# Four kinds of tile turned by a product with the identity instead of TensorE's transpose mode

**Trace summary.** One profiled execution on the slowest core, in us unless ns is written; L12 is line 12 of the kernel. 1 busy time (PEld: TensorE's weight loads), 2 busy tenths in 40 slices (PEclk: granted clock), 3 DMA queues, 4 the chain that ended last, 5 costly groups with the idle time before them and its releaser, 6 DMA issues.

```text
span 3021.0 us, 34963 instructions
## 1 busy us (share of the span) xinstructions
PE 1682.7 (56%) x7207; PEld 1305.8 (43%) x7207; DVE 2137.4 (71%) x4286; ACT 520.6 (17%) x1857; POOL 2093.0 (69%) x2109
## 2 busy tenths in 40 slices
PE   0001101144427887888888885554598576666663
PEld 0000000144414555666666663443355375566663
DVE  6499988998886887999999995555643364545442
ACT  0001100233312221122222211000343201111111
POOL 7777777477765774776666634776577777777776
PEclk9999995555555665555555555555665587777776
DMA  8812221477732443111111111222122200000000
GB/s 61 76 38 64 43 57 24 113 159 154 148 74 54 94 91 73 23 27 26 26 26 26 25 22 30 38 39 37 27 46 46 47 15 14 15 15 15 16 16 10
DMA packets 408368, 147.24 MB, mean 49 GB/s; under 512 B 326006, under 2 KB 382217, under 8 KB 408296
## 3 DMA queue, kind: packets, MB, share of 16 engines
q1 hardware_dynamic: 301024, 63.98, 11.0%
q0 software_dynamic: 62720, 39.11, 8.8%
q10 hardware_dynamic: 44552, 43.40, 6.9%
HBM read 67.42 MB, written 66.20 MB: 44 GB/s over the span
## 4 chain that ended last, share of the span: by engine, by line
DVE 36%; issue 27%; POOL 22%; DMA 4%; PE 4%; ACT 2%; another core or an unknown queue 2%; DVEq 1%; POOLq 1%; ACTq 0%; SPq 0%
POOL row L609 14%; POOL out L623 7%; DVE late L1810 5%; DVE early L1447 4%; DVE msg L1820 3%; DVE early L1448 3%; DMA row<-states,win 2%; DVE early L1873 2%; DVE late L1793 2%; DVE early L1711 1%; DVE msg L1817 1%; PE bank L795 1%; DMA row<-edge_x,win 1%; DVE late L1800 1%
## 5 line engine op out<-in xcount | busy, mean ns | idle before, releaser
L609 POOL DMA_INDIRECT row<-states,win x784 | 780.2, 995 | 318.8 <-issue 218.1
L641 POOL DMA_INDIRECT row<-in_x,win x392 | 392.5, 1001 | 126.1 <-issue 114.3
L937 PE MATMUL bank<-late,zs 128*128 128x128 f32 x1568 | 278.3, 360 | 214.6 <-DVE msg L1883 188.3
L937 PEld LDWEIGHTS bank<-late,zs 128*128 128x128 f32 x1568 | 270.5, 273 | 226.2 <-issue 226.2
L1711 DVE TENSOR_TENSOR_SCAN early<-flag,early,bank 32x512 f32<-32x512 f32 x192 | 241.2, 1256 | 150.7 <-DMA flag<-cont_d 66.8
L623 POOL DMA_INDIRECT out<-early,win_p x196 | 260.6, 1330 | 73.9 <-issue 57.7
L1873 DVE TENSOR_TENSOR early<-row,kept_g 128x2048 f32<-128x2048 f32 x49 | 112.6, 2298 | 270.2 <-DMA row<-states,win 270.2
L727 PE MATMUL bank<-ident,early 128*128 128x128 f32 x116 | 38.5, 445 | 433.4 <-DVEq L1461 375.4
L609 POOL DMA_INDIRECT row<-edge_x,win x196 | 208.6, 1064 | 91.1 <-issue 51.5
L623 POOL DMA_INDIRECT out<-row,win_p x196 | 205.1, 1047 | 89.8 <-issue 57.2
L609 POOL DMA_INDIRECT row<-res_g,win x196 | 209.1, 1067 | 66.3 <-issue 54.0
(11 more groups left out here) (370 smaller groups left out, 3719.5 us busy)
## 6 DMA issues: line engine op xcount, KB each, us to landing
flag<-cont_d SPq DMA_DIRECT2D x196, 64.0 KB
states<-early SPq DMA_DIRECT2D x49, 256.0 KB, 2.5
row<-states,win POOLq DMA_INDIRECT x784
kept_g<-in_x ACTq DMA_DIRECT2D x39, 320.0 KB, 3.8
states<-kept_g ACTq DMA_DIRECT2D x39, 320.0 KB
out<-kept_g ACTq DMA_DIRECT2D x39, 320.0 KB
kept<-row SPq DMA_DIRECT2D x147, 64.0 KB
row<-in_x,win POOLq DMA_INDIRECT x392
```

The costliest lines, as they stand in the source:

```text
L609: pool.indirect_dma_start(dest, None, tab, bass.IndirectOffsetOnAxis(win[:, turn, j, slot, c:c + 1], 0))\
L641: pool.indirect_dma_start(row[:, s, c, j * F:(j + 1) * F], None, x, bass.IndirectOffsetOnAxis(win[:, turn, j, s, c:c + 1], 0))\
L937: last = pe.matmul(psum[1 + s % 2][:, 0:P].rearrange("p (c e) -> p c e", c=GC), w3_d[:, q, :], v3[:, q, :, :], start=(q == 0), stop=(q == 15))
```

**Starting point.**

- time of the profiled execution: 3022.82 us
- its span: 3021.0 us
- TensorE products: 1682.7 us busy (56%), 7207 records
- TensorE weight loads: 1305.8 us busy (43%), 7207 records
- VectorE: 2137.4 us (71%)
- GpSimd: 2093.0 us (69%)
- ScalarE: 520.6 us (17%)
- mean granted clock of TensorE: 0.649

**Reference program.**

```python
edge_index = jnp.stack([src, dst])
x = _layernorm(x + _L0_gnn_ref(x, edge_index, ...), axis=-1)                            # attention with 4 heads
x = _layernorm(x + _L1_gnn_ref(x, edge_weight, edge_attr_3, edge_index, ...), axis=-1)  # messages by a radial network and harmonics
x = _layernorm(x + _L2_gnn_ref(x, edge_index, ...), axis=-1)                            # attention by queries and keys
x = _layernorm(x + _L3_gnn_ref(x, edge_attr_3, edge_index, ...), axis=-1)               # messages by 16 harmonics, one projection
```

```python
msg = att[:, :, None] * hp[:, dst, :]
agg = jax.vmap(lambda m: jax.ops.segment_sum(m, src, num_segments=n))(msg)
```

**Patch.** Four calls of `pe.transpose(out, tile, ident)` become `pe.matmul(out, tile, ident, start=True, stop=True)`. In both, the tile is what is loaded as weights and the identity is what is streamed. The other turns of the kernel (of the sort, the softmax and the weights) keep the transpose mode.

```diff
@@ turn_rows (layer 0)
-                        last = pe.transpose(psum[0][0:width, c * P:(c + 1) * P], row[:, s, c, 0:width], ident[:, :])
+                        last = pe.matmul(psum[0][0:width, c * P:(c + 1) * P], row[:, s, c, 0:width], ident[:, :], start=True, stop=True)
@@ turn_weighted (layers 0 and 2)
-                        last = pe.transpose(psum[1 + s % 2][:, c * P:(c + 1) * P],
-                                            xw[:, s % 2, c, :, :].rearrange("p h f -> p (h f)"), ident[:, :])
+                        last = pe.matmul(psum[1 + s % 2][:, c * P:(c + 1) * P],
+                                         xw[:, s % 2, c, :, :].rearrange("p h f -> p (h f)"), ident[:, :], start=True, stop=True)
@@ turn_msg (layers 1 and 3)
-                        last = pe.transpose(psum[5 + s % 2][0:F, c * P:(c + 1) * P], msg[:, s, c, :], ident[:, :])
+                        last = pe.matmul(psum[5 + s % 2][0:F, c * P:(c + 1) * P], msg[:, s, c, :], ident[:, :], start=True, stop=True)
@@ turn_ends (layer 2)
-                    last = pe.transpose(psum[1 + s % 2][0:F, c * P:(c + 1) * P], ends[:, s, c, :], ident[:, :])
+                    last = pe.matmul(psum[1 + s % 2][0:F, c * P:(c + 1) * P], ends[:, s, c, :], ident[:, :], start=True, stop=True)
```

**After the run.** The edit hardly moved the run time (+0.41%).

The kernel with the change takes 3034.27 us (median of 9 runs, 3026.78 to 3040.49), the kernel before 3023.25 us (median of 9, 3013.86 to 3027.99). The ratio is 1.0041, 95% interval 1.0028 to 1.0053: 12.4 us slower, between 8.5 and 16.0 us (the ratio less one, times 3023.25).

The account below looks back on a forecast made before the run. It took TensorE to bound layer 0's value loop, VectorE layer 1, GpSimd's issue layer 3, and ends, turn and scan layer 2's query loop. Terms summed to +61 us, less 13: +48, 3067 us, 8 in 10 between 2990 and 3115.

Parts of the forecast that it names:

- The cost of a turn: On TensorE, a group of four turns grows from about 1.05 to 2.0 us, one record a turn becoming two.
- The total of 280 us more busy time: Six loops of 49 groups, 294 groups: about 280 us more busy TensorE at the lower clock.
- The value loops, +40 us: Layers 0 and 2: a group goes from 5.14 to 6.1 us at low clock; +25 us and +15 us.
- The reason given for a higher clock: On TensorE, more products on the full array may raise the granted clock; 13 us taken off the sum.
- the 13 us taken off: Deducted from the +61 us sum because the granted clock may rise, leaving +48 us.
- The strongest other side, 2990 us if the clock rises: Value loops and layer 1: clock rises from 0.53 towards full, other products halve, kernel near 2990 us; chance of faster 0.18.
- The query loop, +12 us: Layer 2: VectorE's ends, turn and scan follow one another; round goes from 4.53 to 5.4 us, stage average near 5.1; +12 us.
- The row loop, +6 us: Layer 0's row loop: its turns wait for gathers; +6 us.
- Layers 1 and 3, +3 us: Layer 1 is bound by VectorE, layer 3 by GpSimd's issue; together +3 us.

**Why the prediction missed the size.**

The forecast was 48 us slower, 3067 us; it is 12.4 us slower, 3034.27 us, inside the range, which was wide. The side was right, the size was four times too large.

The main cause of what was measured: a turn by a product takes two records on TensorE where the transpose mode takes one, but four of the six loops hide that, and in the other two it shows only as a lag behind GpSimd's gathers, which nearly keep their pace. In layer 0's row loop the longer turn lies in a ring of TensorE, ScalarE and VectorE: from the last gather to the first turn of weighted rows it is 81.6 us before and 88.4 us after, and with the gathered rows alone changed the kernel was 9.1 us slower (5.4 to 12.7). In layer 2's query loop VectorE stands idle until the turn is done: its last product starts 2.4 us behind the last gather before and 7.5 us after, the stretch is 6.2 us longer, and with the segment ends alone changed the kernel was 7.0 us slower (3.9 to 9.7). The two value loops, in which the forecast had most of the loss, lose nothing (+0.4 and -1.6 us): GpSimd heads their chains of waits, and TensorE's granted clock rises with its load, from 0.61 to 0.70 and from 0.68 to 0.79.

- **The cost of a turn: right.** It was forecast that a group of four goes from about 1.05 to 2.0 us at the lower clock, one record a turn becoming two. The records went from 1176 to 2352, and a group of segment ends from 1.01 to 1.89 us. The product that already turned a tile (0.49 us) was a good stand-in. The total of 280 us more busy time at the lower clock came out as 173.9 us, mostly where the clock was not the lower one: the weighted rows took 56.0 us more for 392 turns, where the gathered rows, at a clock of 0.50, took 44.9 us more for 196.
- **The value loops, +40 us: wrong, and this is the step that failed.** It was said that a group goes from 5.14 to 6.1 us "wherever the granted clock is low", 25 us in layer 0 and 15 us in layer 2, with the low clock's share taken as given. (The rows shown do not give the 25 us either: 49 groups at 0.96 us would be 47 us, and a clock of 0.53 is low nearly all the time.) Measured, from the first turn in the loop to the next stage: +0.4 and -1.6 us. The granted clock rose from 0.61 to 0.70 and from 0.68 to 0.79. It is not a constant that the kernel is subject to; in these loops it followed the load. With the weighted rows turned four times each, 12 more records a group than before, it rose to 0.94 and 0.96 and the kernel took 3.3 us more (0.3 to 6.1), where 8.1 us a group at the lower clock would have meant some 145 us in each loop (49 groups, 8.1 less 5.14 us). The pace of 5.0 us a group in layer 0's value loop is not TensorE's own: from 960 us on, GpSimd's gathers have 44.6% of its chain of waits before and 43.4% with four turns, and no line of TensorE has over 1%; only in the loop's first 35 us is TensorE in the chain. The 40 us that the forecast went by (38.39 us busy at a clock of 0.53) were the fullest of the loop; in the four other stretches of 40 us between 960 and 1160 us TensorE was busy for 33.19 to 36.04 us at 0.60 to 0.76. Its groups alternate: before, TensorE worked a while at the full clock (two products of L795 in 1.05 us), got ahead, waited 2.05 us for VectorE's weighted rows, and went on at the lower clock (the same two in 1.92 us). That the mean clock rises as turns are added is measured; what makes it rise is not. Fewer such waits are not it: TensorE's waits for VectorE's weighted rows in this loop were 23.6 us in 18 before and 20.0 us in 14 after, but 33.8 us in 35 with four turns, each at most 2.0 us long and not 2.4. An engine that was busy 38.39 us of 40 looked like the bound, and had a second speed in hand.
- **The reason given for a higher clock, and the 13 us taken off for it: not the reason, and too small.** It was said that denser products on the full array may raise the clock. With the three kinds turned twice in transpose mode and no product more, it rose as much (0.72 and 0.78, against 0.60 and 0.70 on the same chip with only the segment ends changed); with products it was 0.74 and 0.76 there. The Trainium skill, page "TensorE: Matmul & The Clock Gate", Part 4: PE-mode transpose, says that transpose-mode work doesn't count as busy for the clock in the same way, so that the full clock does not engage for it. The runs here differ: with nothing but more transpose-mode records it went from 0.62 (gathered rows alone changed, same chip) to 0.94. The measurement decides.
- **The strongest other side, 2990 us if the clock rises: its first half happened.** The clock rose in the value loops, though not in layer 1, where it was 0.50 before and after. But the time did not fall, since with TensorE out of the way layer 0's loop still goes at 5.0 us a group: 241.2 us from the first to the last turn at a clock of 0.94, 240.3 us before at 0.61.
- **The query loop, +12 us: right mechanism, half the size.** The chain of ends, turn and scan was read rightly, and the round grew as forecast, to 5.4 us. With VectorE's products put before the scan, the scan's wait for the turn went from 112.2 to 2.1 us and the loop from 261.0 to 248.8 us. But of the 14.6 us that the loop grew, only 6.2 reach the next stage, since the gathers set when the last product can start. Before, the last turn was done ahead of the gathers, and the last product still waited for its rows and started 13.0 us after that turn; after the change it waits for no gather and starts 4.6 us after. The gathers take 254.1 us before and 255.3 us after, the product's lag behind them goes from 2.4 to 7.5 us, and what follows takes 52.7 us both times. With the products ahead of the scan the lag is 2.4 us again.
- **The row loop, +6 us: right size, wrong reason.** It was put down to turns that wait for gathers. That wait is what disappeared: TensorE waited 91.3 us for them between 560 and 845 us before, and not at all in this stretch after, where it waited for the copy that frees its PSUM bank. The longer turns left more work behind the last gather: 88.4 us from it to the first weighted turn and not 81.6, and 89.4 us and not 82.5 with this part alone changed. The whole stretch is 3.4 us longer in the two traces, as its gathers took 298.2 us and not 301.6, and 6.7 us longer with this part alone.
- **Layers 1 and 3, +3 us: right.** +0.3 and -0.4 us, with VectorE busy 548 of 600 us in layer 1 and TensorE idle for 196 us ahead of its projections in layer 3.

The single parts sum to 16 us where the whole is 12.4; the intervals (3.9 to 9.7, 5.4 to 12.7, 8.5 to 16.0) leave room for that. The traces have a spread of the same size: the stretch ahead of the row loop, in which nothing is changed, is 533.9 to 540.5 us long, and layer 3 is 598.7 to 606.8 us long in the four kernels that turn its messages as before. So that the two traces differ by 11.9 us, near the 12.4, is in part luck: 3.6 us of it lie ahead of any changed line.

The alternation in layer 0's value loop of the kernel before (TensorE's timeline: start us, us, line, what, idle before and its end) looks like this; the same two records of L795 take 1.05 us ahead of the wait and 1.92 us behind it, and from then on the groups run back to back:

```profile
1020.28 1.05 PE L795 MATMUL bank<-zs,mix 128*32 128x512 f32 x2
1023.38 1.09 PE L785 MATMUL bank<-ident,xw 128*128 128x128 f32 x4 [2.05 <-DVE xw L1697]
...
1026.66 1.92 PE L795 MATMUL bank<-zs,mix 128*32 128x512 f32 x2
1028.51 1.12 PE L785 MATMUL bank<-ident,xw 128*128 128x128 f32 x4
```

**What to carry to other kernels.**

Before you add up busy time at a low granted clock, look over the whole loop whether the engine's groups alternate between full and half speed, and whether another engine heads the loop's chain of waits: then added work may be paid by the clock. Turn f32 tiles in transpose mode where a turn lies between two other engines, since a product doubles it, and ask of each loop which single chain of waits paces it, not which engine is fullest. And read a loop together with what drains behind it: one grew by 14.6 us here and cost the stretch 6.2, another kept the pace of its gathers and lost 6.8 us behind the last of them.

**What the runs showed of the hardware that was not expected.**

An f32 product left two TensorE records and two weight loads in the trace, a transpose of the same operands one (784 and 392 for 392 turns), at the same 421 ns median duration of one record of the gathered rows in both forms. The granted clock rose with TensorE's load in the value loops in either form, from 0.61 to 0.94. It did not in layer 1, where TensorE was busy for 497 and 539 us of 600 and the clock was 0.50 both times, nor in the row loop, where it was busy for 113 and 164 us of 240 (600 to 840 us), at 0.50 too. No run here tells what is different in these loops.
